# Moving the row normalisation of a transformer layer from ScalarE to VectorE, with the order of three GpSimd and two later steps changed

### Which function is being tuned?

```python
def _layer(x, wqkv, qs, ksc, wo, lg, lb, w1, b1, w2, b2):
    h = shift_token(x)                      # second half of the columns comes from the row before
    q, k, v = split(h @ wqkv)               # 8 heads of 64
    q = l2norm(q) * qs;  k = l2norm(k) * ksc;  q, k = rotary_xpos(q, k)
    o = local_attention(q, k, v)            # windows of 128 rows, each sees itself and the one before
    x = x + o @ wo
    h = shift_token(x)
    mu = h.mean(-1, keepdims=True)          # <- the change is here
    var = h.var(-1, keepdims=True)
    h = (h - mu) / jnp.sqrt(var + 1e-05) * lg + lb
    h = h @ w1 + b1
    a, g = jnp.split(h, 2, axis=-1)
    h = a * jax.nn.gelu(g, approximate=False)
    x = x + h @ w2 + b2
```

### Which lines change?

The rows are normalised on VectorE, in one operation per 128x128 block that subtracts the mean and multiplies by `rstd`, so `offset` and its two GpSimd operations go. For stream 0 this stands in VectorE's order at attention unit 17, where ScalarE had it; for stream 1 it stands after hidden parts 2 and 3. The split of stream 0's turned rows moves one unit later on both engines (18 to 19, 19 to 20). On GpSimd, `Y + b2` no longer waits for the low parts `n_low`, and `rstd` of stream 1 comes after it instead of ahead of it. One semaphore (the PSUM bank with the shifted rows is emptied) stands for both "bank free" and "rows normalised", now raised by VectorE after all eight blocks.

```diff
--- before.py
+++ after.py
@@ -1430,11 +1430,10 @@
 
 
     TURN_AT = {1: len(TILE_UNITS) - 2, 2: len(TILE_UNITS) - 1}
-    WO_AT, LATE_AT, NORM_AT, NT_AT, HIGH_AT, LOW_AT, RSTD_AT = 14, 15, 17, 18, 18, 19, 14
+    WO_AT, LATE_AT, NORM_AT, NT_AT, HIGH_AT, LOW_AT, RSTD_AT = 14, 15, 17, 18, 19, 20, 14
 
 
     HIDDEN_PARTS = (0,), (1,), (2, 3), (4, 5)
-    NORM_AFTER = 2
     U = len(ATTN_UNITS)
     TLAG, DLAG, PLAG, VLAG, OLAG, RB, TR, TB = 2, 1, 3, 5, 6, 4, 3, 2
     with R.stack:
@@ -1461,7 +1460,7 @@
         nmax, den, rden = ([R.sb(f"{n}{i}", [NT]) for i in range(RB)] for n in ("nmax", "den", "rden"))
         halves = [R.sb(f"halves{s}", [NT, 2, 6]) for s in two]
         stats = [R.sb(f"stats{s}", [NT, 2]) for s in two]
-        vare, rstd, offset = ([R.sb(f"{n}{s}", [NT]) for s in two] for n in ("vare", "rstd", "offset"))
+        vare, rstd = ([R.sb(f"{n}{s}", [NT]) for s in two] for n in ("vare", "rstd"))
 
 
         flat3 = lambda x: x[:].rearrange("p w b j -> p (w b j)")
@@ -1544,18 +1543,19 @@
         M8 = len(TILE_UNITS)
         sq = Sig(R.sem("squares_ready"), M8)
         ssum = Sig(R.sem("square_sums"), M8)
-        pstep = Sig(R.sem("pool_step"), 3 * STREAMS)
+        pstep = Sig(R.sem("pool_step"), STREAMS)
         root = Sig(R.sem("norms"), M8)
         clipped = Sig(R.sem("norms_clipped"), M8)
         roped = Sig(R.sem("rotated"), M8)
         rnorm = Sig(R.sem("norm_ready"), M8)
         q_ready, k_ready = Sig(R.sem("q_ready"), M8, M8), Sig(R.sem("k_ready"), M8)
+        smax = Sig(R.sem("scores_ready"), U)
         probs = Sig(R.sem("probs_ready"), U)
         rd = Sig(R.sem("sums_inverted"), U)
         shares = Sig(R.sem("probs_divided"), U)
         stat = Sig(R.sem("stats_ready"), STREAMS * NT)
         step = Sig(R.sem("vector_step"), STREAMS * 2 * NT)
-        rs, rows_normed = Sig(R.sem("rstd_ready"), STREAMS), Sig(R.sem("rows_normed"), STREAMS)
+        rs = Sig(R.sem("rstd_ready"), STREAMS)
         yb2 = Sig(R.sem("bias_added"), STREAMS)
         cleared = Sig(R.sem("rest_cleared"), STREAMS)
         fin = Sig(R.sem("out_ready"), STREAMS)
@@ -1605,7 +1605,7 @@
                             sp.dma_start(X3[s], x3b[p * STREAMS + s]).then_inc(x3_in[s].sem, 16)
                         for s in two:
 
-                            hold(sp, K.sp_passed, *rows_normed.at(t, s + 1))
+                            hold(sp, K.sp_passed, *ring.moved(t, ("late", s)))
                             sp.wait_ge(*yb2.at(t, s + 1))
                             hold(sp, K.sp_passed, *stored[s].at(t, 0))
                             sp.dma_start(Y[s][:], yb[(t + 1) * STREAMS + s]).then_inc(y_in[s].sem, 16)
@@ -1665,11 +1665,7 @@
                             hold(pool, K.pool_passed, *stat.at(t, (s + 1) * NT))
                             nc.gpsimd.tensor_scalar(vare[s][:], stats[s][:, :, 1], 1e-5, None, ALU.add).then_inc(*pstep.up())
                             pool.wait_ge(*pstep.now(t))
-                            nc.gpsimd.tensor_tensor(rstd[s][:], vare[s][:], K.half[:, 0:NT], ALU.pow).then_inc(*pstep.up())
-                            pool.wait_ge(*pstep.now(t))
-                            nc.gpsimd.tensor_tensor(offset[s][:], stats[s][:, :, 0], rstd[s][:], ALU.mult).then_inc(*pstep.up())
-                            hold(pool, K.pool_passed, *pstep.now(t))
-                            nc.gpsimd.tensor_scalar(offset[s][:], offset[s][:], -1.0, None, ALU.mult).then_inc(*rs.up())
+                            nc.gpsimd.tensor_tensor(rstd[s][:], vare[s][:], K.half[:, 0:NT], ALU.pow).then_inc(*rs.up())
 
                         for u in range(U):
 
@@ -1688,10 +1684,8 @@
                         for s in two:
                             hold(pool, K.pool_passed, *ring.moved(t, ("wo", s, NT // 2 - 1)))
                             nc.gpsimd.memset(plain(HH[s][:, MH - 1, :]), 0.0).then_inc(*cleared.up())
-                            if s:
-                                rstd_of(s)
-                            hold(pool, K.pool_passed, *n_low.at(t, (s + 1) * KD))
                             nc.gpsimd.tensor_tensor(O[s][:, :, D:2 * D], Y[s][:], b2[:].unsqueeze(1).broadcast_to([P, NT, D]), ALU.add).then_inc(*yb2.up())
+                        rstd_of(1)
                         for x in (cleared, pstep, k_ready, roped, shares, yb2, rs):
                             x.close()
 
@@ -1707,7 +1701,7 @@
 
                 v.wait_ge(consts, 4)
                 v.wait_ge(tgs, 1)
-                credit(v, q_ready, ring.emptied["heads"])
+                credit(v, q_ready, ring.emptied["late"], ring.emptied["heads"])
                 start_ring(v, ring.emptied["V"], ring.rank[("hT", 0, 0)] - 1, lambda: low_hT(-1))
                 wide = lambda x, shape: x.broadcast_to(shape)
                 hf = LD // 2
@@ -1794,6 +1788,13 @@
                             hold(v, K.v_passed, *step.at(t, first + 2 * NT))
                             for i in range(NT):
                                 nc.vector.bn_aggr(stats[s][:, i, :], halves[s][:, i].rearrange("p a b -> p (a b)")).then_inc(*stat.up())
+
+                        def normalize(s):
+                            v.wait_ge(*rs.at(t, s + 1))
+                            for i in range(NT):
+                                nc.vector.tensor_scalar(O[s][:, i, 0:P], Y[s][:, i, 0:P], stats[s][:, i, 0:1], rstd[s][:, i:i + 1], ALU.subtract, ALU.mult)
+                                ins = nc.vector.tensor_scalar(O[s][:, i, P:D], later(s)[:, i, :], stats[s][:, i, 0:1], rstd[s][:, i:i + 1], ALU.subtract, ALU.mult)
+                            ins.then_inc(*ring.out(("late", s)))
 
                         def affine(s):
 
@@ -1837,6 +1838,8 @@
                                 add_wo(0)
                             if k == LATE_AT:
                                 stats_of(0)
+                            if k == NORM_AT:
+                                normalize(0)
                             if k == NT_AT:
                                 affine(0)
                             if k == LOW_AT:
@@ -1879,6 +1882,7 @@
                         stats_of(1)
                         for m in HIDDEN_PARTS[2]:
                             hidden_whole(m)
+                        normalize(1)
                         for m in HIDDEN_PARTS[3]:
                             hidden_whole(m)
                         hidden_low(MH - 1)
@@ -1892,7 +1896,7 @@
                         low_hT(t)
                         new_y(1, 0)
                         new_y(1, 1)
-                        for x in (ssum, clipped, rnorm, q_ready, rd, stat, step, fin, n_low, hid_low, ring.emptied["V"], ring.emptied["heads"]):
+                        for x in (ssum, clipped, rnorm, q_ready, rd, stat, step, fin, n_low, hid_low, ring.emptied["V"], ring.emptied["late"], ring.emptied["heads"]):
                             x.close()
 
             @block.scalar
@@ -1900,7 +1904,7 @@
                 act.wait_ge(g_in, 16)
                 nc.scalar.activation(tg[:], gb[:], ACT.Tanh).then_inc(tgs, 1)
                 act.wait_ge(vones, 2 * STREAMS)
-                credit(act, ring.emptied["S"], ring.emptied["late"], *stored)
+                credit(act, ring.emptied["S"], *stored)
 
                 def high_hT(t):
                     for s in two:
@@ -1936,18 +1940,6 @@
                             pair, g, s = ATTN_UNITS[u]
                             act.wait_ge(*ring.ready(t, ("o", u)))
                             nc.scalar.activation(OT[s][:, pair, g * 2 * P:(g + 1) * 2 * P], ring.bank(("o", u))[:, 0:2 * P], ACT.Copy).then_inc(*o_high.up())
-
-                        def normalize(s):
-
-                            act.wait_ge(*rs.at(t, s + 1))
-                            late_rows = ring.bank(("late", s))[:].rearrange("p (t d) -> p t d", t=NT)
-                            factors = lambda i: dict(bias=offset[s][:, i:i + 1], scale=rstd[s][:, i:i + 1])
-                            for i in range(NT):
-                                ins = nc.scalar.activation(O[s][:, i, P:D], late_rows[:, i, :], ACT.Identity, **factors(i))
-                            ins.then_inc(*ring.out(("late", s)))
-                            for i in range(NT):
-                                ins = nc.scalar.activation(O[s][:, i, 0:P], Y[s][:, i, 0:P], ACT.Identity, **factors(i))
-                            ins.then_inc(*rows_normed.up())
 
                         def high_nT(s):
                             for k in range(KD):
@@ -1987,8 +1979,6 @@
                                 act.wait_ge(*ring.ready(t, name))
                                 first = P if ATTN_UNITS[k - PLAG][1] == 0 else 0
                                 nc.scalar.activation(flat3(PT[(k - PLAG) % TR])[:, first:4 * P], ring.bank(name)[:, first:4 * P], ACT.Copy).then_inc(*ring.out(name))
-                            if k == NORM_AT:
-                                normalize(0)
                             if k == HIGH_AT:
                                 high_nT(0)
```

(6 more changed lines are left out.)

### What does the profiler show before the change?

The page is one execution under the profiler, slowest core; times in us unless marked ns, Lnnn a source line. Parts: engine busy times, 40 slices in busy tenths (PEclk is TensorE's granted clock), DMA queues, the critical chain, the costliest instruction groups (busy, mean ns, idle before and its releaser), DMA issues.

```text
span 2027.2 us, 34435 instructions
## 1 busy us (share of the span) xinstructions
PE 1631.0 (80%) x10467; PEld 1310.6 (65%) x10467; DVE 1229.8 (61%) x3430; ACT 936.5 (46%) x2468; POOL 820.3 (40%) x747
## 2 busy tenths in 40 slices
PE   7588238666267889889998988889899898989888
PEld 3377235544156668668767867766787786778677
DVE  7288468611168745855774685487458558746854
ACT  2444003121155843664484474357437544844743
POOL 6177310067346621740552263155217305522630
PEclk9786558888588999999999999988998999999999
DMA  5453420064452001001000100400010000001001
GB/s 167 101 159 121 131 80 1 2 159 69 115 195 81 23 11 54 22 12 32 23 22 22 43 22 12 149 3 22 11 54 22 12 32 23 23 21 44 22 12 53
DMA packets 108285, 110.53 MB, mean 55 GB/s; under 512 B 16668, under 2 KB 103440, under 8 KB 108080
## 3 DMA queue, kind: packets, MB, share of 16 engines
q1 hardware_dynamic: 74992, 74.17, 12.2%
q10 hardware_dynamic: 26944, 25.32, 3.7%
q0 software_dynamic: 6144, 8.52, 2.6%
HBM read 68.92 MB, written 39.08 MB: 53 GB/s over the span
## 4 chain that ended last, share of the span: by engine, by line
PE 48%; DVE 8%; ACT 6%; issue 5%; POOL 2%; DMA 0%; ACTq 0%; DVEq 0%; POOLq 0%; SPq 0%; PEldq 0%
PE layer_bank L124 10%; PE layer_bank L125 10%; PE layer_bank L126 10%; PE layer_bank L2164 4%; PE layer_bank L2151 4%; PE layer_bank L2137 4%; ACT layer_scores L1981 3%; PE layer_bank L2060 2%; POOL layer_rstd L1668 1%; PE layer_bank L2078 1%; POOL layer_scores L1684 1%; DVE layer_halves L1792 1%; PE layer_bank L2044 1%; DVE layer_halves L1793 1%; DVE layer_scores L1731 1%
## 5 line engine op out<-in xcount | busy, mean ns | idle before, releaser
L1658 POOL TENSOR_TENSOR layer_along_t<-layer_along_t,layer_scores 128x1024 f32<-128x1024 f32 x64 | 174.1, 2720 | 256.9 <-DVE layer_scores L1732 251.6
L1981 ACT ACTIVATE layer_scores<-layer_scores,layer_nmax 128x256 f32<-128x256 f32 (+1 forms) x512 | 240.0, 474 | 63.2 <-DVE layer_nmax L1821 63.2
L1821 DVE CUSTOM_DVE_ANT_0 layer_scores<-layer_bank,layer_mask 128x256 f32<-128x256 f32 (+1 forms) x512 | 169.2, 387 | 51.9 <-PE layer_bank L2137 46.7
L124 PE MATMUL layer_bank<-layer_wqkv_high,layer_hT 128*128 128x512 f32 x384 | 160.0, 417 | 34.4 <-DVE layer_wqkv_low_r L1717 24.6
L2014 ACT ACTIVATE layer_scores<-layer_bank,layer_b_g 128x512 f32<-128x512 f32 x96 | 65.9, 686 | 208.8 <-PE layer_bank L126 208.6
L1681 POOL TENSOR_TENSOR layer_scores<-layer_scores,layer_rden 128x256 f32<-128x256 f32 (+1 forms) x128 | 103.1, 826 | 133.5 <-DVE layer_rden L1775 133.5
L2151 PE MATMUL layer_bank<-keep_ident,layer_scores 128*128 128x128 f32 x896 | 130.3, 287 | 32.1 <-POOL layer_scores L1684 24.2
L126 PE MATMUL layer_bank<-layer_wqkv_high,layer_oT 128*128 128x512 f32 x384 | 154.5, 402 | 0.0
L125 PE MATMUL layer_bank<-layer_wqkv_low_r,layer_hT 128*128 128x512 f32 x384 | 154.5, 402 | 0.0
L124 PE MATMUL layer_bank<-layer_hT,layer_w_high 128*128 128x512 f32 (+1 forms) x352 | 140.8, 400 | 17.1 <-DVE layer_oT L1809 17.1
L2137 PE MATMUL layer_bank<-layer_qkT 64*128 64x256 f32 (+1 forms) x1024 | 139.9, 394 | 11.1 <-DVE layer_scores L1732 6.1
(11 more groups left out here) (335 smaller groups left out, 4372.2 us busy)
## 6 DMA issues: line engine op xcount, KB each, us to landing
layer_y<-y SPq DMA_DIRECT2D x18, 512.0 KB, 3.8
mlstm_m<-running_max SPq DMA_DIRECT2D x16, 512.0 KB, 7.0
layer_along_t<-x SPq DMA_DIRECT2D x16, 512.0 KB, 4.3
y<-layer_o ACTq DMA_DIRECT2D x16, 512.0 KB, 3.8
out<-layer_along_t ACTq DMA_DIRECT2D x16, 512.0 KB, 4.5
expert_rows<-router_row ACTq DMA_DIRECT2D x8, 528.0 KB, 4.6
first_ctx<-ctx SPq DMA_DIRECT2D x8, 512.0 KB, 8.8
nrm_x<-x SPq DMA_DIRECT2D x8, 512.0 KB, 9.0
```

The costliest lines, as they stand in the source:

```text
L124: nc.tensor.matmul(out, wh, dh, start=start, stop=False)
L1658: nc.gpsimd.tensor_tensor(T1[i][:], T1[i][:], T2[i], ALU.add).then_inc(*roped.up())
L1821: ins = nc.vector.tensor_tensor_reduce(SM[k % RB][:, c, own, :], psum[:, own, :], mask[:, own, :], -1.0, 3.0e38, ALU.add, ALU.min, nmax[k ...
L1981: ins = nc.scalar.activation(x, x, ACT.Exp, bias=nmax[k % RB][:, c:c + 1], scale=-1.0, accum_out=den[k % RB][:, c:c + 1])
```

### How fast was the old version?

| what | value |
|---|---|
| time, median of 3 runs | 2024.99 us (2023.46 to 2028.91) |
| profiled execution: its own time, its span | 2028.91 us, 2027.2 us |
| mean granted TensorE clock | 0.894 of full speed |
| busy: TensorE, VectorE, ScalarE, GpSimd | 1631.0 (80%), 1229.8 (61%), 936.5 (46%), 820.3 (40%) us |
| normalising on ScalarE, one 128x128 block, 128 in all | 457 ns (L1946, from PSUM), 496 ns (L1949, from SBUF), medians |
| statistics on VectorE, one 128x128 block (L1792, L1793) | 0.28 us |
| `offset` on GpSimd, per sequence | 312 ns (L1670) and 242 ns (L1672), medians of 16 |

### Faster or slower?

Slower: a run takes 1.3% more time than it did.

The changed kernel took 2052.68 us (median of 4 runs, 2048.98 to 2058.81) against 2026.95 us before in the same measurement: ratio 1.0127, 95% interval 1.0100 to 1.0154. It is slower by about 26 us. The profiled execution took 2057.56 us, its span is 2055.8 us.

What follows compares the result with a forecast made beforehand. It took TensorE's three stalls near the normalisation in each of eight turns as the limit. 8 x (0.65 + 0.45) = 9 us plus 5 us of clock gave 14 us: 2011 us, range 1997 to 2020.

Steps and rivals of the forecast that it cites:

- the size of the eight blocks: VectorE's normalisation in stream 0: blocks of 0.2 to 0.28 us each, ending near 1428.3 as TensorE would need the bank.
- strongest way to slower: Stream 0: blocks and division stretch each other, bank freed a microsecond late, 1 us a turn lost, about 2033 us; slower 0.05.
- waits for nothing on the path: GpSimd's bias addition, moved earlier: claimed to wait for nothing on the path; no time was counted for it.
- GpSimd free earlier for stream 0: Without the two offset operations the last division starts at about 1426.25 instead of 1426.89; worth 0.65 us a turn.
- less ScalarE work ahead of the GELUs for stream 1: ScalarE loses 3.2 us of work that held up the GELUs; only 0.3 to 0.6 us saved, say 0.45.
- clock term: Slow clock behind the 3.0 and 2.5 us stalls partly vanishes as they shrink; 5 us counted of 10 over eight turns.

### Why was the prediction wrong?

The forecast was 2011 us (1997 to 2020), a gain of 14 us, with a chance of 0.84 for faster. The kernel became 26 us slower, 2052.68 against 2026.95 us, ratio 1.0127 (1.0100 to 1.0154).

**The cause.** In each of eight turns, VectorE normalises four 128x128 blocks of stream 0 (the first sequence of the turn's pair) from SBUF and four from PSUM. A block from SBUF takes 0.33 us, but one that starts beside a GpSimd tensor operation is held until GpSimd has ended: one took 2.30 us beside the attention division and the fill with zeros behind it, one 2.05 us beside the bias addition, which the change itself had moved there. So the eight blocks took 5.6 us. The PSUM bank with the shifted rows is freed only behind the last of them, and TensorE needs that bank for the second half of the last attention weights, so it stood still for up to 3.1 us more in each turn, 24.0 us in all. The stretch from the first statistics of stream 0 to its affine step (VectorE's first work on the turned rows) grew from 10.31 to 13.60 us. With the SBUF blocks in a form that also writes a sum and is not held up, every one of them took 0.40 us, TensorE's wait for the bank fell to 1.3 us in all, and the kernel was level with the one before (ratio 0.9997, 0.9970 to 1.0023), so the extra work on VectorE is not the cause. With the four PSUM blocks first and the bank freed behind them, and nothing else put back, the kernel took 2033.62 us (ratio 1.0033), so the emptied bank is how most of the delay reached TensorE.

A smaller part is TensorE's clock. The wait for the bank, 3.0 us a turn, less the 0.7 us gained on the wait for the division is 2.3 of the 3.29 us lost. The other 1 us is, as an estimate by subtraction, TensorE's work at a lower clock: over the stretch its granted clock was 0.70 to 0.81 in all eight turns after, and 0.84 to 0.87 in six turns and 1.00 in two before.

**The step that failed** is the size of the eight blocks, "some 0.2 to 0.28 us each", ending near 1428.3 just as TensorE would need the bank. Where nothing holds them up, as for stream 1 in the changed kernel, they take 0.33 (SBUF) and 0.40 us (PSUM) and start 0.25 and 0.32 us apart, 2.4 us for eight; that would have been about in time. Two of them took seven and six times as long. The prediction did name "VectorE's blocks and GpSimd's division, now at the same time", a late bank and 2033 us as its strongest way to slower. The path was right. But the two do not "stretch each other": the division kept its 1.90 us, and VectorE's block alone was held. The size was 1 us a turn where 3.3 us were measured, and the chance of 0.05 was far too small. The bias addition was said to be harmless ("waits for nothing on the path"); it holds up the path through VectorE without waiting for anything. With the bias addition and stream 1's `rstd` alone put back in their old places, TensorE's wait for the bank fell from 24.0 to 11.2 us and the kernel took 2035.13 us (ratio 1.0019).

**The trace of the kernel before already showed it.** An operation of VectorE on only 16 numbers a partition, with one tensor input in SBUF, met GpSimd's rotation sum there:

```profile
1370.23 2.74 POOL L1658 TENSOR_TENSOR layer_along_t<-layer_along_t,layer_scores 128x1024 f32<-128x1024 f32 x1
```

```profile
1372.16 0.84 DVE L1739 TENSOR_SCALAR layer_norm<-layer_norm 128x16 f32<-128x16 f32 x1 [0.28 <-ACT layer_norm L1925]
```

```profile
L1739 DVE TENSOR_SCALAR layer_norm<-layer_norm x64: 164/166/2427, 630.2 to 1894.0; 128x16 f32<-128x16 f32 x64
```

Its median is 0.166 us and its longest 2.43 us. Here it ends at 1373.00, 0.03 us behind GpSimd's end at 1372.97; all nine of its executions over 0.3 us overlap that rotation sum and end 0.03 to 0.04 us behind it. A minimum and a maximum fifteen times apart, for one shape, was the sign to follow before costing eight new operations of that kind.

The Trainium skill, page "SBUF — State Buffer", section "Who interferes with whom", states it as a rule: `tensor_scalar`, except the form that writes out its accumulator, can enter a mode that uses two ports, and then it and GpSimd exclude each other, whoever starts first holding the ports for the whole instruction. This case agrees in three points: the block from SBUF that started 0.14 us behind the division took 2.30 us, the form with the sum took 0.40 us in the same place, and the block from PSUM took 0.40 us beside the bias addition. The Trainium skill's page "VectorE: DVE Perf Modes", section "Why PSUM operands drop a tier", gives the reason for the last: that mode needs both SBUF read ports, so an operand in PSUM rules it out. A GpSimd operation held up by VectorE shows in no run here.

**What held.** The forecast had GpSimd free earlier for stream 0, and less ScalarE work ahead of the GELUs for stream 1. Without the two `offset` operations GpSimd goes on from the power to the division earlier: TensorE's wait for it fell from 24.2 to 18.5 us, 0.7 us a turn where 0.65 was forecast. Stream 1 gained 0.26 us a turn in its own stretch (13.08 to 12.82 us) where 0.45 us was forecast. Both gains are real and were covered by the loss. With the PSUM blocks first, the bank freed behind them and the bias addition back in its old place, the kernel took 2019.99 us, ratio 0.9945 (0.9923 to 0.9968), some 10 to 11 us faster than before. The forecast without its clock term was 9 us, but that the two are so near is in part luck: the repaired kernel's gain holds a clock gain too, as follows.

**The clock term** expected 5 us, as shorter waits would leave fewer slow stretches. It did not show in the changed kernel: the waits shrank to 2.3 us, yet the granted clock behind the one in stream 1 was still 0.58, and in stream 0 it fell in every turn. In the kernel with both repairs it showed in part:

| stretch from the first statistics of stream 0 to its affine step | turns at clock 1.00 | other turns |
|---|---|---|
| kernel before | 2 turns, 9.22 us | 6 turns, 10.46 to 10.79 us at 0.84 to 0.87 |
| changed kernel | none | 8 turns, 13.19 to 13.67 us at 0.70 to 0.81 |
| PSUM blocks first and bias addition late | 5 turns, 8.5 us | 3 turns, 9.4 to 10.1 us at 0.83 to 0.89 |

At the full clock the stretch gained 0.7 us, the size forecast for the earlier division; the rest of its mean gain (10.31 to 8.95 us) is turns that now ran at the full clock. With the PSUM blocks first alone, five turns kept the full clock behind the 2.3 us wait of stream 0, and in the turn looked at it fell to 0.56 behind the next idle time of 2.3 us: the slow stretch had moved.

### What carries over to other kernels?

Before moving an operation to VectorE, ask what GpSimd does at that moment: a 0.33 us `tensor_scalar` from SBUF to SBUF took up to 2.3 us beside GpSimd's tensor operations, one from PSUM or one that also sums did not. Look for one line whose minimum and maximum are far apart for the same shape, and compare its end with GpSimd's. When one semaphore is made to mean both "bank free" and "all rows done", every delay of the rows becomes a delay of the ring; free the bank behind its own last reader.

### What did the runs show of the hardware that was not expected?

- An SBUF-to-SBUF `tensor_scalar` of 128x128 took 0.33 us alone, 2.30 us when it started 0.14 us behind a GpSimd `tensor_tensor` of 1.90 us that a fill of 0.53 us followed, and 2.05 us beside a `tensor_tensor` of 2.44 us; even 16 numbers a partition waited, 0.166 us in the median and 2.43 us at most.
- GpSimd's fill with zeros, which reads no tensor, seems to hold such a block as its `tensor_tensor` does. In the changed kernel and the three experiments with the plain form, in all eight turns, the first SBUF block that started beside the division ended 0.08 us behind the end of the fill (0.54 to 0.55 us behind the division's), whether it had started 0.14 or 1.42 us into the division. No run leaves the fill out.
- The form with a sum took 0.397 us (64 blocks, 0.394 to 0.401) plus 0.08 us for the readout, and never waited. Though slower alone, it saved about 4 us a turn in the stretch (13.60 to 9.55 us).
- A wait of TensorE of 2.3 us was followed by a full granted clock in one place and by 0.56 to 0.58 in another; the length of the last wait alone does not tell which.
